# Passing the normalised residuals of tiles 0 and 1 through VectorE and SBUF transfers, with new step orders

## The diff under test

The rows of `ynorm` of tiles 0 and 1 are no longer transposed by TensorE. They are written in blocks into `rows_turned`, turned there by VectorE (`tz`), and carried to `rows_landed` by four transfers (`passz`); `zhi` and `zlo` read them from there. These are the two buffers of the rows of x, so the two pairs of semaphores become one pair, and the counts run on from x's. TensorE's list loses Z.0.0, Z.0.1, Z.1.0 and Z.1.1; F.0.0 moves from behind Q.3.2 to behind O.1.1. All other lists and the order of the loads are new as well: many weight splits change engine; `ynorm.1.0`, `xnorm.2.0`, `xnorm.3.0`, `res2.2.0` and `res2.3.0` go from VectorE to GpSimd, `xnorm.3.1` and `res2.0.1` the other way, and VectorE has two copies of probabilities fewer (copy.0.5, copy.0.6 and copy.3.5 go, copy.0.2 comes).

```diff
 LOADS = """
-w0.0 w1.0 w1.1 w0.1 x0 w0.2 w1.2 w1.3 w2.0 w0.3 w2.3 w2.1 w2.2 wk.3 wq.2 ctx wk.0 wq.0 wk.1 wk.2 wq.3 wq.1 x1 wv.1 bq
-bk wv.2 x2 wv.0 bv wv.3 bf wo.3 wo.0 wo.1 wo.2 bo x3
+w0.0 w1.0 w0.2 w1.1 w0.1 x0 w1.2 w0.3 w2.0 w1.3 w2.3 w2.1 w2.2 wq.3 wq.1 wk.2 wq.2 wk.1 bq wk.0 ctx wq.0 x1 bk wk.3
+wv.1 wv.0 x2 wo.2 wv.3 wv.2 wo.0 wo.3 x3 bf bo wo.1 bv
...
     "tensor": """
...
-        T.0.0 T.0.1 Q.1.3 S.1.0 T.0.2 T.0.3 T.0.4 T.0.5 T.0.6 T.0.7 X.0.0 Q.2.0 S.1.1 X.0.1 Q.2.1 O.0.0 Q.2.2 Q.2.3
-        S.2.0 O.0.1 Q.3.0 Q.3.1 Z.0.0 X.1.0 S.2.1 Q.3.2 F.0.0 Q.3.3 Z.0.1 X.1.1 S.3.0 O.1.0 O.1.1 F.0.1 Z.1.0 S.3.1
-        X.2.0 X.2.1 F.1.0 O.2.0 T.3.4 Z.1.1 O.2.1 T.3.5 F.1.1 T.3.6 T.3.7 X.3.0 X.3.1 Z.2.0 O.3.0 Z.2.1 O.3.1 F.2.0
-        Z.3.0 F.2.1 Z.3.1 F.3.0 F.3.1 F.3.2
+        T.0.0 Q.1.3 T.0.1 S.1.0 T.0.2 T.0.3 T.0.4 T.0.5 X.0.0 Q.2.0 T.0.6 Q.2.1 T.0.7 S.1.1 X.0.1 Q.2.2 O.0.0 Q.2.3
+        S.2.0 O.0.1 Q.3.0 Q.3.1 X.1.0 S.2.1 Q.3.2 X.1.1 Q.3.3 O.1.0 S.3.0 O.1.1 F.0.0 F.0.1 X.2.0 X.2.1 S.3.1 O.2.0
+        O.2.1 F.1.0 T.3.4 T.3.5 F.1.1 T.3.6 T.3.7 X.3.0 X.3.1 Z.2.0 O.3.0 O.3.1 Z.2.1 F.2.0 Z.3.0 F.2.1 Z.3.1 F.3.0
+        F.3.1 F.3.2
...
     "scalar": """
-        hi.w1.0 hi.w0.0 hi.w0.2 hi.w1.2 hi.w1.3 hi.w0.3 hi.w2.0 hi.w2.3 hi.w2.1 fhi.0.0 hi.w2.2 fhi.0.1 fhi.0.2 fhi.0.3
...
+        hi.w1.0 hi.w0.1 hi.w1.2 hi.w0.3 hi.w2.0 hi.w1.3 hi.w2.3 hi.w2.1 hi.w2.2 fhi.0.0 fhi.0.1 fhi.0.2 fhi.0.3 hi.wq.1
...
     "vector": """
-        lo.w0.0 hi.w1.1 hi.w0.1 xstat.0.0 lo.w0.2 lo.w1.2 xnorm.0.0 lo.w1.3 xnorm.0.1 lo.w0.3 lo.w2.0 lo.w2.3 lo.w2.1
...
+        lo.w1.0 hi.w0.0 hi.w0.2 hi.w1.1 lo.w0.1 lo.w1.1 xstat.0.0 lo.w1.2 lo.w0.3 xnorm.0.1 lo.w2.0 xnorm.0.0 lo.w1.3
...
+        rec.2.0 tp.1.6 tp.1.7 max.2.3 rec.2.1 res.0.1 rec.2.2 ystat.0.1 tp.2.0 tp.2.1 max.2.4 rec.2.3 tz.0.0 max.2.5
+        clo.1.0 tz.0.1 rec.2.4 max.2.6 max.2.7 rec.2.5 clo.1.1 tp.2.2 tp.2.3 rec.2.6 tp.2.4 tp.2.5 rec.2.7 res.1.0
+        ystat.1.0 max.3.0 tp.2.6 tp.2.7 max.3.1 zlo.0.0 rec.3.0 res.1.1 max.3.2 zlo.0.1 ystat.1.1 max.3.3 tz.1.0
+        rec.3.1 ynorm.1.1 tz.1.1 rec.3.2 arg.0.0 tp.3.0 clo.2.0 clo.2.1 arg.0.1 max.3.4 rec.3.3 max.3.5 max.3.6 tp.3.1
...
     "gpsimd": """
-        lo.w1.0 lo.w1.1 lo.w0.1 xrstd.0.0 lo.wk.3 lo.ctx.0 lo.wq.3 xrstd.1.0 lo.wv.1 lo.wv.0 xrstd.2.0 norm.0.0 lo.wv.3
...
+        lo.w0.0 lo.w0.2 xrstd.0.0 lo.wk.2 lo.wk.1 lo.wk.0 lo.wq.0 lo.wk.3 xrstd.1.0 xrstd.2.0 xnorm.2.0 lo.wv.0
...
     "sync": """
-        passx.2.0 passx.3.0 pass.1.0 pass.1.1 pass.1.2 pass.1.3 pass.2.0 pass.2.1 pass.2.2 pass.2.3 pass.3.0 pass.3.1
-        store.0.1 store.0.0 store.1.0 store.1.1 store.2.0 store.2.1 store.3.0 store.3.1 store.3.2
+        passx.2.0 passx.3.0 pass.1.0 pass.1.1 pass.1.2 pass.1.3 pass.2.0 passz.0.0 pass.2.1 pass.2.2 pass.2.3 passz.1.0
+        pass.3.0 pass.3.1 store.0.0 store.0.1 store.1.0 store.1.1 store.2.0 store.2.1 store.3.0 store.3.1 store.3.2
...
     def count_zn(t):
 
-        return sum(u <= t for u in zn_by_dma)
+        return len(xn_by_dma) + sum(u <= t for u in zn_by_dma)
...
-        xn_turned, xn_moved = (sem(n) if xn_by_dma else None for n in ("xn_turned", "xn_moved"))
-        zn_turned, zn_moved = (sem(n) if zn_by_dma else None for n in ("zn_turned", "zn_moved"))
+        blocks_turned, blocks_moved = sem("blocks_turned"), sem("blocks_moved")
...
             if t in zn_by_dma:
-                eng.wait_ge(zn_moved, 16 * BLOCKS * count_zn(t))
+                eng.wait_ge(blocks_moved, 16 * BLOCKS * count_zn(t))
                 return rows_in(s)
...
             if t in zn_by_dma:
-                if xn_by_dma:
-                    eng.wait_ge(xn_moved, 16 * BLOCKS * len(xn_by_dma))
                 if count_zn(t) > 1:
-                    eng.wait_ge(zn_moved, 16 * BLOCKS * (count_zn(t) - 1))
+                    eng.wait_ge(blocks_moved, 16 * BLOCKS * (count_zn(t) - 1))
                 eng.tensor_scalar(rows_out(s), by_blocks(x_sb[t][:, s]), mv2[:, s, 0:1], rstd2[:, s:s + 1],
                                   ALU.subtract, ALU.mult).then_inc(zn_done[s], 1)
                 return
```

More of the change, by code:

```diff
@@ L69 @@
     "tensor": """
-        WH.0.0 W.0.0 HOLD.0.2 HOLD.0.1 HOLD.0.0 WH.0.1 W.0.1 WH.0.2 W.0.2 WH.0.3 W.0.3 XT.0.0 XT.0.1 W.1.0 W.1.1 W.1.2
-        K.0.0 K.0.1 K.0.2 K.0.3 Q.0.0 Q.0.1 KT.0.0 Q.0.2 S.0.0 XT.1.0 XT.1.1 Q.0.3 W.1.3 Q.1.0 Q.1.1 S.0.1 V.0.0 Q.1.2
-        T.0.0 T.0.1 Q.1.3 S.1.0 T.0.2 T.0.3 T.0.4 T.0.5 T.0.6 T.0.7 X.0.0 Q.2.0 S.1.1 X.0.1 Q.2.1 O.0.0 Q.2.2 Q.2.3
-        S.2.0 O.0.1 Q.3.0 Q.3.1 Z.0.0 X.1.0 S.2.1 Q.3.2 F.0.0 Q.3.3 Z.0.1 X.1.1 S.3.0 O.1.0 O.1.1 F.0.1 Z.1.0 S.3.1
-        X.2.0 X.2.1 F.1.0 O.2.0 T.3.4 Z.1.1 O.2.1 T.3.5 F.1.1 T.3.6 T.3.7 X.3.0 X.3.1 Z.2.0 O.3.0 Z.2.1 O.3.1 F.2.0
@@ L75 @@
-        Z.3.0 F.2.1 Z.3.1 F.3.0 F.3.1 F.3.2
+        WH.0.0 HOLD.0.1 W.0.0 HOLD.0.0 HOLD.0.2 WH.0.1 W.0.1 WH.0.2 W.0.2 WH.0.3 XT.0.0 W.0.3 XT.0.1 W.1.0 W.1.1 W.1.2
+        K.0.0 K.0.1 K.0.2 Q.0.0 K.0.3 Q.0.1 KT.0.0 Q.0.2 S.0.0 XT.1.0 XT.1.1 Q.0.3 W.1.3 Q.1.0 Q.1.1 S.0.1 V.0.0 Q.1.2
+        T.0.0 Q.1.3 T.0.1 S.1.0 T.0.2 T.0.3 T.0.4 T.0.5 X.0.0 Q.2.0 T.0.6 Q.2.1 T.0.7 S.1.1 X.0.1 Q.2.2 O.0.0 Q.2.3
+        S.2.0 O.0.1 Q.3.0 Q.3.1 X.1.0 S.2.1 Q.3.2 X.1.1 Q.3.3 O.1.0 S.3.0 O.1.1 F.0.0 F.0.1 X.2.0 X.2.1 S.3.1 O.2.0
@@ L76 @@
+        O.2.1 F.1.0 T.3.4 T.3.5 F.1.1 T.3.6 T.3.7 X.3.0 X.3.1 Z.2.0 O.3.0 O.3.1 Z.2.1 F.2.0 Z.3.0 F.2.1 Z.3.1 F.3.0
+        F.3.1 F.3.2
     """,
     "scalar": """
-        hi.w1.0 hi.w0.0 hi.w0.2 hi.w1.2 hi.w1.3 hi.w0.3 hi.w2.0 hi.w2.3 hi.w2.1 fhi.0.0 hi.w2.2 fhi.0.1 fhi.0.2 fhi.0.3
-        hi.wk.3 hi.ctx.0 xhi.0.0 fhi.1.0 hi.wk.0 xhi.0.1 hi.wq.0 fhi.1.1 hi.wk.2 hi.wq.1 qbias.0.0 fhi.1.2 hi.wv.1
-        qbias.0.1 kscale.0.0 hi.wv.0 hi.wv.2 qbias.0.2 hi.wv.3 exp.0.0 exp.0.1 xhi.1.0 xhi.1.1 exp.0.2 exp.0.3
@@ L81 @@
[L81 to L85, removed]
@@ L86 @@
-        copy.3.6 copy.3.7 tanh.1.1 chi.3.0 chi.3.1 zhi.2.0 zhi.2.1 zhi.3.0 tanh.2.0 zhi.3.1 tanh.2.1 tanh.3.0 tanh.3.1
-        tanh.3.2
+        hi.w1.0 hi.w0.1 hi.w1.2 hi.w0.3 hi.w2.0 hi.w1.3 hi.w2.3 hi.w2.1 hi.w2.2 fhi.0.0 fhi.0.1 fhi.0.2 fhi.0.3 hi.wq.1
+        hi.wk.2 xhi.0.0 hi.wq.3 fhi.1.0 hi.wk.1 xhi.0.1 hi.ctx.0 hi.wk.0 fhi.1.1 hi.wq.0 fhi.1.2 hi.wk.3 qbias.0.0
+        qbias.0.1 kscale.0.0 hi.wv.2 hi.wv.3 hi.wo.2 qbias.0.2 exp.0.0 exp.0.1 xhi.1.0 xhi.1.1 exp.0.2 exp.0.3
+        qbias.0.3 hi.wo.1 qbias.1.0 fhi.1.3 qbias.1.1 exp.0.4 exp.0.5 exp.0.6 exp.0.7 xhi.2.0 qbias.1.2 copy.0.1
@@ new lines @@
+        xhi.2.1 qbias.1.3 exp.1.0 copy.0.5 exp.1.1 exp.1.2 chi.0.0 exp.1.3 copy.0.6 qbias.2.0 copy.0.7 hi.wo.3
+        qbias.2.1 exp.1.4 chi.0.1 exp.1.5 exp.1.6 exp.1.7 xhi.3.0 xhi.3.1 qbias.2.2 qbias.2.3 exp.2.0 exp.2.1 exp.2.2
+        exp.2.3 qbias.3.0 qbias.3.1 chi.1.0 exp.2.4 exp.2.5 chi.1.1 exp.2.6 exp.2.7 qbias.3.2 zhi.0.0 zhi.0.1 qbias.3.3
+        exp.3.0 exp.3.1 exp.3.2 exp.3.3 chi.2.0 chi.2.1 tanh.0.0 exp.3.4 zhi.1.0 exp.3.5 exp.3.6 zhi.1.1 tanh.0.1
+        exp.3.7 copy.3.5 tanh.1.0 copy.3.6 copy.3.7 chi.3.0 chi.3.1 zhi.2.0 tanh.1.1 zhi.2.1 zhi.3.0 tanh.2.0 zhi.3.1
@@ L88 @@
+        tanh.2.1 tanh.3.0 tanh.3.1 tanh.3.2
     """,
     "vector": """
-        lo.w0.0 hi.w1.1 hi.w0.1 xstat.0.0 lo.w0.2 lo.w1.2 xnorm.0.0 lo.w1.3 xnorm.0.1 lo.w0.3 lo.w2.0 lo.w2.3 lo.w2.1
-        flo.0.0 lo.w2.2 flo.0.1 flo.0.2 flo.0.3 hi.wq.2 xlo.0.0 lo.wq.2 flo.1.0 hi.wk.1 lo.wk.1 lo.wq.0 lo.wk.0 lo.wk.2
-        hi.wq.3 flo.1.1 xlo.0.1 lo.wq.1 xstat.1.0 kbias.0.0 xnorm.1.0 xnorm.1.1 flo.1.2 xstat.2.0 max.0.0 max.0.1
-        xnorm.2.1 hi.wo.3 xnorm.2.0 max.0.2 rec.0.0 max.0.3 xlo.1.0 xlo.1.1 hi.wo.0 hi.wo.1 lo.wv.2 tx.2.0 tx.2.1
@@ L94 @@
[L94 to L103, removed]
@@ L104 @@
-        zlo.2.1 res.3.1 ystat.3.1 arg.2.0 res2.1.1 ynorm.3.1 arg.2.1 zlo.3.0 zlo.3.1 res2.2.0 arg.3.0 arg.3.1 res2.3.0
-        res2.3.1 arg.3.2 res2.3.2
+        lo.w1.0 hi.w0.0 hi.w0.2 hi.w1.1 lo.w0.1 lo.w1.1 xstat.0.0 lo.w1.2 lo.w0.3 xnorm.0.1 lo.w2.0 xnorm.0.0 lo.w1.3
+        lo.w2.3 lo.w2.1 lo.w2.2 flo.0.0 flo.0.1 flo.0.2 flo.0.3 hi.wq.2 lo.wq.1 lo.wq.3 flo.1.0 xlo.0.0 lo.ctx.0
+        flo.1.1 lo.wq.2 xlo.0.1 xstat.1.0 flo.1.2 hi.wv.0 kbias.0.0 xnorm.1.1 xnorm.1.0 xstat.2.0 lo.wv.2 max.0.0
@@ new lines @@
+        lo.wv.3 max.0.1 rec.0.0 max.0.2 hi.wv.1 max.0.3 rec.0.1 xlo.1.0 xlo.1.1 lo.wv.1 xnorm.2.1 rec.0.2 tx.2.0 tx.2.1
+        rec.0.3 max.0.4 max.0.5 max.0.6 flo.1.3 max.0.7 hi.wo.0 vals.0.0 rec.0.4 rec.0.5 lo.wo.2 copy.0.0 rec.0.6
+        xstat.3.0 xlo.2.0 max.1.0 max.1.1 rec.0.7 copy.0.3 copy.0.2 max.1.2 max.1.3 rec.1.0 xlo.2.1 copy.0.4 xnorm.3.1
+        clo.0.0 tx.3.0 tx.3.1 rec.1.1 rec.1.2 tp.1.0 rec.1.3 max.1.4 tp.1.1 max.1.5 max.1.6 rec.1.4 max.1.7 tp.1.2
+        clo.0.1 tp.1.3 tp.1.4 rec.1.5 rec.1.6 res.0.0 tp.1.5 ystat.0.0 rec.1.7 max.2.0 max.2.1 max.2.2 xlo.3.0 xlo.3.1
@@ new lines @@
+        rec.2.0 tp.1.6 tp.1.7 max.2.3 rec.2.1 res.0.1 rec.2.2 ystat.0.1 tp.2.0 tp.2.1 max.2.4 rec.2.3 tz.0.0 max.2.5
+        clo.1.0 tz.0.1 rec.2.4 max.2.6 max.2.7 rec.2.5 clo.1.1 tp.2.2 tp.2.3 rec.2.6 tp.2.4 tp.2.5 rec.2.7 res.1.0
```

(37 more changed lines are left out.)

## What the kernel has to compute

```python
x = x + attention(layernorm(x), ctx)           # 16 heads of 32, keys and values from ctx, softmax over 128 keys
x = x + tanh(layernorm(x) @ w0 @ w1 @ w2 + bias)
```

## Baseline

| | |
|---|---|
| time, median of three runs | 140.24 us |
| the profiled execution: its time / its span on the slowest core | 139.16 / 137.3 us |
| spans of the eight cores | 136.3 to 137.3 us |
| PE (TensorE matmul) busy | 130.0 us, 95% of the span |
| DVE (VectorE) busy | 115.4 us, 84% |
| ACT (ScalarE) busy | 89.0 us, 65% |
| POOL (GpSimd) busy | 78.7 us, 57% |
| chain that ended last, by engine | PE 83%, DVE 9%, DMA 3%, ACT 1%, issue 1% |

### Profiler output for the unedited kernel

The page is one execution under the profiler, slowest core; times in us unless marked ns, Lnnn a source line. Parts: engine busy times, 40 slices in busy tenths (PEclk is TensorE's granted clock), DMA queues, the critical chain, the costliest instruction groups (busy, mean ns, idle before and its releaser), DMA issues.

```text
span 137.3 us, 3067 instructions; the slowest of 8 cores (136.3 to 137.3 us)
## 1 busy us (share of the span) xinstructions
PE 130.0 (95%) x1026; PEld 109.0 (79%) x1026; DVE 115.4 (84%) x235; ACT 89.0 (65%) x341; POOL 78.7 (57%) x77
## 2 busy tenths in 40 slices
PE   6899999999999999789999999999999999999980
PEld 6768888889989899477988788788688876888880
DVE  0169879999899889999999899999899967497881
ACT  3306597606799899996979989598496517103331
POOL 2274007033727979869989999917789762011300
PEclk9999999999999999999999999999999999999998
DMA  3999999999900420000783676578025730011044
GB/s 107 241 312 312 299 328 338 306 314 269 299 20 0 96 61 0 0 0 5 185 204 77 153 155 134 118 168 199 9 41 112 173 132 0 5 73 59 20 153 153
DMA packets 13695, 19.33 MB, mean 141 GB/s; under 512 B 1648, under 2 KB 8048, under 8 KB 13680
## 3 DMA queue, kind: packets, MB, share of 16 engines
q1 hardware_dynamic: 13680, 19.14, 50.3%
HBM read 10.75 MB, written 2.10 MB: 94 GB/s over the span
## 4 chain that ended last, share of the span: by engine, by line
PE 83%; DVE 9%; DMA 3%; ACT 1%; issue 1%; DVEq 0%; SPq 0%
PE ps L755 57%; PE ps L762 10%; PE ps L862 6%; PE ps L891 5%; PE ps L777 4%; DMA w_raw<-in_w 3%; DVE neg_max L651 2%; PE ps L873 1%; DVE probs_t L468 1%; DVE w_lo L322 1%; DVE st L693 1%; ACT w_hi L317 1%; DVE xn_t L665 1%; DVE ve L698 1%; DVE rows_turned L346 1%
## 5 line engine op out<-in xcount | busy, mean ns | idle before, releaser
L588 ACT ACTIVATE probs<-ps,neg_max 128x128 f32<-128x128 f32 x128 | 45.3, 404 | 6.0 <-DVE neg_max L651 5.9
L558 POOL TENSOR_TENSOR probs<-probs,rden 128x512 f32<-128x512 f32 x32 | 33.9, 1075 | 8.2 <-DVE rden L656 8.1
L588 ACT ACTIVATION_READ_ACCUMULATOR probs<-ps,neg_max 128x1 f32 x128 | 31.1, 243 | 0.0
L651 DVE TENSOR_REDUCE neg_max<-ps 128x4 f32<-128x512 f32 x32 | 21.0, 669 | 1.1 <-PE ps L862 1.0
L755 PE MATMUL ps<-xn_t,wq_hi 128*128 128x256 f32 x128 | 20.4, 285 | 0.5 <-DVE xn_t L665 0.5
L755 PEld LDWEIGHTS ps<-xn_t,wq_hi 128*128 128x128 f32 x128 | 17.3, 188 | 2.2 <-DVE xn_t L665 0.9
L755 PE MATMUL ps<-wo_hi,ctx_o 128*128 128x512 f32 x64 | 17.6, 399 | 0.0
L720 DVE STREAM_TRANSPOSE probs<-probs 128x512 f32<-128x512 f32 x20 | 13.8, 696 | 0.8 <-POOL probs L558 0.6
L755 PEld LDWEIGHTS ps<-wo_hi,ctx_o 128*128 128x128 f32 x64 | 11.6, 188 | 2.4
L552 POOL TENSOR_TENSOR rstd<-ve,minus_half 128x1 f32<-128x1 f32 x8 | 4.7, 585 | 14.6 <-DVE ve L714 14.6
L609 ACT ACTIVATE q<-ps,b_q 128x256 f32<-128x256 f32 x16 | 8.1, 536 | 5.3 <-PE ps L755 5.3
(11 more groups left out here) (111 smaller groups left out, 289.9 us busy)
## 6 DMA issues: line engine op xcount, KB each, us to landing
probs_t<-probs SPq DMA_DIRECT2D x40, 128.0 KB, 2.6
w_raw<-in_w SPq DMA_DIRECT2D x8, 256.0 KB, 7.7
x_sb<-in_x SPq DMA_DIRECT2D x4, 512.0 KB, 12.2
out_y<-work SPq DMA_DIRECT2D x7, 256.0 KB, 2.6
w_raw<-in_w_t SPq DMA_DIRECT2D x4, 256.0 KB, 6.2
wk_raw<-in_wk_t SPq DMA_DIRECT2D x4, 256.0 KB, 9.4
wq_raw<-in_wq_t SPq DMA_DIRECT2D x4, 256.0 KB, 9.5
wv_raw<-in_wv_t SPq DMA_DIRECT2D x4, 256.0 KB, 12.4
```

Of the source, the lines that this page charges most:

```text
L558: nc.gpsimd.tensor_tensor(unit(t, n), unit(t, n), by_row, ALU.mult).then_inc(norm_done, 1)
L588: last = nc.scalar.activation(unit(t, n)[:, :, i], scores, ACT.Exp, bias=neg_max[:, n, i:i + 1], accum_out=den[:, n, i:i + 1])
L651: nc.vector.tensor_reduce(neg_max[:, n], by_slot(ps[:, SCORE_BANKS[n % HG]]), AX.X, ALU.max, negate=True).then_inc(max_done, 1)
```

## A guess before measuring

The prediction took TensorE to bound the kernel from 60 to 100 us, with VectorE close behind. It summed 140.24 - 1.76 (transposes) - 0.5 (opening) to 138.0 us, kept 0.3 us for new waits, and forecast 138.3 us, range 136.9 to 140.3 us.

## Timing with the edit

The kernel needs nearly the same time, 0.48% more.

| | before | changed |
|---|---|---|
| time, median of 20 runs each | 139.75 us | 140.46 us |
| ratio | | 1.0048, 95% interval 1.0031 to 1.0066 |
| span, median core / slowest core of a run | 137.0 / 137.6 us | 137.75 / 138.55 us |
| PE instructions | 1026 | 1010 |
| DVE busy (core 7) | 115.4 us | 115.2 us |

(The spans are medians over runs; those of before come from the 24 runs beside the experiments.) The forecast was 138.3 us; the kernel became 0.5% slower.

A forecast was written before the change was run, and what follows sets the result against it.

The forecast's parts named there:

- VectorE would cast one of the first two weight chunks beside ScalarE: At the start, ScalarE's two casts in turn take 1.15 us on the chain; sharing them may give back about 0.5 us.
- 0.3 us for waits: Allowance added to the forecast time for new waits of TensorE on a VectorE that is 95% full.
- The base: Time of the kernel before from which the forecast subtracted its gains: 140.24 us.
- Four transpose steps of 0.44 us leave a full engine: Residual's transposes on TensorE: four steps of four matmuls go, taking 1.76 us off; nothing is added to TensorE's list.
- TensorE is busy 39.98 of 40 us: From 60 to 100 us TensorE was taken to bound the kernel, with VectorE close behind at 38.2 us.
- The new list lets F.0.0 start two output projections later, ... which should cover it: TensorE's list: later F.0.0, and F.1.0 behind O.2.1, should cover the residual's longer way of some 8 us.
- the residual's new way 8 us: Residual, from statistics to halves: normalise, turn, 2.7 us of transfer and split take some 8 us.
- The rival I named: Between 60 and 80 us, late turns or GpSimd normalisations cost 1 to 2 us a tile: 141.9 us; slower chance 0.12.
- VectorE's total was forecast to stay: VectorE: 2.7 us of turns and 0.85 us for a blocked normalisation, offset by copies, an addition and normalisations given up.

## Afterwards

### Why the prediction was wrong

**The main cause of the measured outcome is the opening, which I had read the wrong way round.** I forecast that VectorE would cast one of the first two weight chunks beside ScalarE and give back 0.5 us. In VectorE's new list that cast (hi.w0.0) stands behind lo.w1.0, which needs ScalarE's cast of the other chunk; and the load of w0.2 was moved ahead of w1.1 and w0.1, which the second step of the fold needs. TensorE's first fold step started at 6.30 us instead of 5.73 us in the median of the cores, and at 6.23 us with the new opening alone in the kernel before. I had taken 1.15 us for two casts from a row and half of it for one, without following the new list to the engine that now had the cast. That step failed in its sign. With the old opening put back into the changed kernel the ratio to before fell from 1.0048 to 0.9988 (0.9954 to 1.0022), and with the new opening put alone into the kernel before it rose to 1.0058 (1.0025 to 1.0090): 0.8 us both ways. What the cast's place, the order of the loads and TensorE's own first steps cost singly was not measured.

**The miss has two halves of about the same size.** The forecast was a gain of 1.96 us, the measurement a loss of 0.7 us. Of these 2.7 us some 1.3 are the opening (0.5 us forecast as a gain, 0.8 us measured as a loss), and some 1.3 are the transposes (1.76 us less 0.3 us for waits forecast, 0.2 us measured with the old opening, which is within the noise of none). The base was off too: the forecast counted from 140.24 us, the median of three executions, where twenty gave 139.75 us, and by luck that brought it 0.5 us nearer to what was measured.

**The metric takes the slowest of eight cores, and the new opening costs that one more than the median core.** Over all executions, the kernel before lost 0.3 us on the median core by the new opening and 0.95 us on the slowest core of a run. The profiles show a way to this: in those of the five kernels with the new opening, 10 of 40 cores reached the second fold step W.0.1 only after 12 us (the others at 10.7 to 11.7 us), and on 9 of those 10 the first four real matmuls ran at about 0.47 us apiece instead of 0.26. With the old opening it was 2 of 24 cores; counts so small could differ as much by chance, so it is likely but not shown that the opening makes such starts more frequent.

**Four transpose steps of 0.44 us leave a full engine: true, but 1.76 us was not the gain.** TensorE's instructions fell by 16, and two of the stretches shortened by just these steps (by 0.44 and 0.92 us). From K.0.0, where the keys are projected, to the last step only 0.25 us of the 1.76 was left. I had read "TensorE is busy 39.98 of 40 us" as "nothing else limits here". In fact the softmax of tile 2 was only some 0.3 us behind: in the kernel before, core 0, the last exponential and its sum ended at 85.84 us and S.3.0 (the scores of tile 3), which needs it, started at 86.17 us:

```profile
85.54 0.30 ACT L588 ACTIVATION_READ_ACCUMULATOR probs<-ps,neg_max 128x1 f32 x1
...
86.17 1.17 PE L862 MATMUL ps<-keys,q 32*128 32x128 f32 x32
```

Neither a busy share nor the chain of waits shows such slack; it has to be looked up at the join.

**"The new list lets F.0.0 start two output projections later, ... which should cover it": this is the step that failed here.** It covered F.0.0 but for 0.2 us in its last pass, on five of eight cores; but F.0.0 had been the cover of something else. Before, 7.25 us of TensorE's work lay between Q.3.2 and S.3.0 (2.78 us of it F.0.0); now 6.8 us lie there (1.42 of Q.3.2, 1.0 of X.1.1, 1.5 of Q.3.3 and 2.86 of O.1.0). At the same time the exponentials came later: they ended 6.93 us after the start of Q.3.2 before, and 7.59 us after it now, and on five of the eight cores S.3.0 started at 7.74 us, behind them. On the other three X.1.1 had waited 1.1 to 1.6 us for the transfers of its probabilities, and S.3.0 came 8.1 to 8.6 us after Q.3.2. Filling the visible wait at X.1.1 with 1.4 us of work (Q.3.3 moved ahead of it) changed nothing where it had been short: S.3.0 7.74 us after Q.3.2, as with 7.75 us.

Why the exponentials came later can be read on core 0 of the changed kernel, where Q.3.2 starts at 78.52 us. GpSimd carries out a normalisation in blocks (2.59 us) and behind it the one of the probabilities that VectorE is to turn (tp.2.1). VectorE waits 0.34 us for these, and in the new list the first maximum of the half tile (max.2.4), for which ScalarE waits, stands behind this turn; before, the turn stood behind the first two maxima:

```profile
75.06 2.59 POOL L401 TENSOR_SCALAR rows_turned<-x_sb,mv,rstd 128x512 f32<-128x512 f32 x1
77.54 1.04 POOL L555 TENSOR_TENSOR probs<-probs,rden 128x512 f32<-128x512 f32 x1
...
78.61 0.71 DVE L717 STREAM_TRANSPOSE probs<-probs 128x512 f32<-128x512 f32 x1 [0.34 <-POOL probs L555]
79.25 0.65 DVE L648 TENSOR_REDUCE neg_max<-ps 128x4 f32<-128x512 f32 x1
...
79.94 0.37 ACT L585 ACTIVATE probs<-ps,neg_max 128x128 f32<-128x128 f32 x1 [1.46 <-DVE neg_max L648]
```

The exponentials of the half tile so begin 1.4 us after Q.3.2 instead of 0.86 us, and from there ScalarE has no gap until they are done. Moving max.2.4 ahead of tp.2.1, with the swap of Q.3.3 and X.1.1 in place, brought the first exponentials back to 0.86 us but not the last: the next maximum stands behind the first turn of the residual, and the copy of X.1.1's result (chi.1.1), which now stands ahead of the last two exponential steps in ScalarE's list, waits for X.1.1. The Trainium skill states in "PSUM — Partial Sum Buffer", section "Engine vs sequencer instructions", that the queues of ScalarE, VectorE and GpSimd are strictly first in, first out; the trace agrees: on core 4 of the changed kernel the maximum for exp.2.6 was ready 4.59 us after the start of Q.3.2, and exp.2.6 began at 4.91 us, behind chi.1.1, whose input had come at 4.4 us.

**I also gave the residual's new way 8 us; it took 11.5.** On core 7 the statistics of the second half were done at 78.1 us, the normalisation on GpSimd ran from 79.6 to 82.2, its turn from 82.3 to 83.0, the transfers and their landing until 88.4, and the high halves were done at 89.6 us; the first low half, behind three steps of VectorE, at 92.5 us. Each of the four transfers carries both halves, so the first half waits for the second. I had summed the durations and left out the places in the queues.

**The rival I named, that a turn or the slow GpSimd normalisation comes late and the maxima and then TensorE wait behind it, was in part what happened, in one tile.** With the old opening and all maxima of that half tile put ahead of the turns (one of the probabilities, two of the residual), the exponentials ended 7.05 us after the start of Q.3.2 and S.3.0 came 0.42 us earlier, so the turns did delay it; but then the residual landed late, TensorE waited for its halves, and the kernel from K.0.0 on took 105.13 us instead of 103.77. VectorE, busy for 38.4 of 40 us, did not serve both in time in either order: whichever of the two it did last was the next limit. For tile 1 the same way cost nothing that shows (the stretch from F.0.1 to F.1.1 is shorter by the full 0.92 us).

**VectorE's total was forecast to stay: 115.4 us before, 115.2 us after.** That sum was right and said nothing about the outcome. I kept 0.3 us for new waits; between Q.3.2 and F.0.1 alone they are 1.2 us.

What stays open: the 0.45 us by which Q.1.0 comes later behind K.0.0, the 0.43 us that the next stretch wins back, and the 0.3 us by which Z.2.0 comes later behind F.1.1 come with other moves in the lists and were not tried alone; and no list was tried in which the residual's new way pays its 1.76 us, so that it can is not shown.

### What to carry to other kernels

When work is taken off the fullest engine, look at every join behind it for how long the other input had been ready: what can be gained at a join is bounded by that slack (0.3 us at S.3.0 here), and not by the length of what was removed, unless the other input comes earlier too. When a consumer is moved later to hide a longer way, ask what it was hiding itself. And read the first microseconds of a new order engine by engine, and as the slowest of all cores: a first matmul 0.5 us later was worth 0.8 us in the time, and a summed table of work per engine does not show it.
